# One product in place of two for the result of the feed-forward loop

### What is the reference?

```python
h = jax.nn.gelu(attended @ fc1_w.T + fc1_b, approximate=False)
cross_attended = h @ fc2_w.T + fc2_b
norm_cross = _layernorm(cross_attended, norm3_w, norm3_b)
self_attended = _attention(norm_cross, norm_cross, norm_cross, scale)
skip_connect = cross_attended + gamma1 * self_attended
return norm_F_L + gamma2 * skip_connect
```

### Which lines change?

The high parts of the factors are written twice into the staging tile: h at columns 0 to 4 and again at 8 to 12, the attended factor at columns 32 to 37 and again at 40 to 45. The matrix `back_all` holds the high part of `back` in its usual rows (0 to 4, 32 to 37, and the same 64 rows below, for the low parts of the factors), and the low part of `back` in rows 8 to 12 and 40 to 45. Two small DMAs put the low part there, once, ahead of the loop. One product over 128 rows then holds all three terms, and `result` has 4 products in a step where it had 8.

```diff
@@ result
-                            nc.tensor.matmul(out4_ps[b][:, tt, :], h5t[:, i, :], back_hi[:], start=True, stop=False)
-                            ins = nc.tensor.matmul(out4_ps[b][:, tt, :], h5t[0:64, i, :], back_lo[0:64, :], start=False, stop=True)
+                            ins = nc.tensor.matmul(out4_ps[b][:, tt, :], h5t[:, i, :], back_all[:], start=True, stop=True)
@@ attended_of
-                    nc.vector.tensor_copy(h5_stage[:, :, 0, 32:32 + RU], au[:]).then_inc(s["au_hi_out"], 1)
+                    twice = h5_stage[:, :, 0, 32:48].rearrange("p i (c r) -> p i c r", c=2)[:, :, :, 0:RU]
+                    nc.vector.tensor_copy(twice, au[:].unsqueeze(2).to_broadcast([P, L, 2, RU])).then_inc(s["au_hi_out"], 1)
@@ split_factors
-                    nc.gpsimd.tensor_copy(h5_stage[:, :, 0, 0:R], h5[:]).then_inc(s["h5_hi_out"], 1)
+                    twice = h5_stage[:, :, 0, 0:16].rearrange("p i (c r) -> p i c r", c=2)[:, :, :, 0:R]
+                    nc.gpsimd.tensor_copy(twice, h5[:].unsqueeze(2).to_broadcast([P, L, 2, R])).then_inc(s["h5_hi_out"], 1)
@@ final_layers, once
-        back_hi, back_lo = (sc.sb(n, [P, D], F16) for n in ("back_hi", "back_lo"))
+        back_all = sc.sb("back_all", [P, D], F16)
+        back_lo = sc.sb("back_lo", [64, D], F16)
+                        sp.wait_ge(s["back_lo_out"], 1)
+                        sp.dma_start(back_all[8:8 + R], back_lo[0:R]).then_inc(s["back_placed"], 16)
+                        sp.dma_start(back_all[40:40 + RU], back_lo[32:32 + RU]).then_inc(s["back_placed"], 16)
+                        sp.wait_ge(s["back_placed"], 32)
-                    nc.vector.tensor_copy(back_hi[:], back[:]).then_inc(s["set5"], 1)
+                    nc.vector.tensor_copy(back_all[:], back[:]).then_inc(s["set5"], 1)
                     dve.wait_ge(s["set5"], 4)
-                    nc.vector.tensor_tensor(back_lo[:], back[:], back_hi[:], ALU.subtract)
+                    nc.vector.tensor_tensor(back_lo[:], back[0:64], back_all[0:64], ALU.subtract).then_inc(s["back_lo_out"], 1)
```

More of the change, by code:

```diff
@@ L1319, in _, with streamed_layers @@
                 run(pool, emit)
-def streamed_layers(nc, weights, norm, consts, context, x2, out, ident, ident16, half_power, norms, w2_wide, fc1, b1_wide, quad, gram, back_hi, back_lo):
+def streamed_layers(nc, weights, norm, consts, context, x2, out, ident, ident16, half_power, norms, w2_wide, fc1, b1_wide, quad, gram, back_all):
     PB = 2
@@ L2091, in final_layers @@
         s = {n: sc.sem(n) for n in (
-            "consts_in", "pool_set", "set1", "set2", "set3", "set4", "set5", "ps1", "ps2", "ps3", "ps4", "ps5", "zero_out")}
+            "consts_in", "pool_set", "set1", "set2", "set3", "set4", "set5", "ps1", "ps2", "ps3", "zero_out", "back_lo_out", "back_placed")}
         with ExitStack() as inner:
@@ L2186, in final_layers @@
         streamed_layers(nc, ff, ff_norm, consts, context, x2, out, ident, ident16, half_power, (nw1, nb1, nw2, nb2), w2_wide, fc1, b1_wide,
-                        quad, gram, back_hi, back_lo)
+                        quad, gram, back_all)
 def constants():
```

### What did one profiled run look like?

One profiled execution on the slowest core, in us unless ns is written; L12 is line 12 of the kernel. 1 busy time (PEld: TensorE's weight loads), 2 busy tenths in 40 slices (PEclk: granted clock), 3 DMA queues, 4 the chain that ended last, 5 costly groups with the idle time before them and its releaser, 6 DMA issues. The chain is left out here.

```text
span 3380.6 us, 86763 instructions
## 1 busy us (share of the span) xinstructions
PE 3137.8 (93%) x32972; PEld 2135.0 (63%) x32972; DVE 2497.6 (74%) x4971; ACT 2030.7 (60%) x3683; POOL 1540.5 (46%) x1843
## 2 busy tenths in 40 slices
PE   4999999999998499999998399999999999999996
PEld 3666666666665377777776356666666666666664
DVE  4999999999997477787786366666666666666652
ACT  3888888888885366666665045444444554455543
POOL 4777777777775455555564012222222222222211
PEclk9999999999998799999999599999999999999996
DMA  1111111111110211111111200000000000000000
GB/s 50 36 33 33 37 36 33 33 40 33 33 34 20 63 52 59 59 55 56 59 59 42 73 26 23 30 30 30 30 30 30 30 30 30 24 30 24 17 14 26
DMA packets 81481, 125.11 MB, mean 37 GB/s; under 512 B 16471, under 2 KB 31404, under 8 KB 80684
## 3 DMA queue, kind: packets, MB, share of 16 engines
q1 hardware_dynamic: 81068, 119.55, 10.9%
HBM read 69.19 MB, written 50.33 MB: 35 GB/s over the span
## 5 line engine op out<-in xcount | busy, mean ns | idle before, releaser
L569 ACT ACTIVATE a_e<-a_scores_ps,a_score_mul 128x1024 f32<-128x1024 f32 x512 | 576.2, 1125 | 151.8 <-PE a_scores_ps L400 139.4
L681 DVE TENSOR_TENSOR a_p<-a_e,a_spread_ps 128x1024 uint8<-128x1024 f32 x512 | 598.2, 1211 | 21.5 <-PE a_spread_ps L427 14.5
L757 POOL TENSOR_TENSOR a_folded<-a_e 128x512 f32<-128x512 f32 x384 | 484.2, 1287 | 5.0 <-ACT a_e L569 3.7
L1747 ACT ACTIVATE ff_gate<-ff_g_ps,ff_bias_g 128x512 f32<-128x512 f32 x256 | 176.0, 687 | 472.2 <-PE ff_g_ps L242 469.9
L1806 DVE SCALAR_TENSOR_TENSOR ff_u<-ff_a_ps,ff_bias_a,ff_gate 128x512 f32<-128x512 f32 x256 | 191.3, 747 | 363.1 <-PE ff_a_ps L242 268.1
L1099 ACT ACTIVATE a_e<-a_scores_ps,a_score_mul 128x512 f32<-128x512 f32 x320 | 215.3, 693 | 134.4 <-PE a_scores_ps L1009 134.3
L1213 DVE TENSOR_TENSOR a_p<-a_e,a_spread_ps 128x512 uint8<-128x512 f32 x320 | 214.1, 687 | 94.5 <-PE a_spread_ps L1031 94.4
L242 PE MATMUL ff_out_ps<-ff_w_hi,ff_u_hi 128*128 128x256 f16 x1024 | 280.7, 274 | 0.0
L242 PE MATMUL ff_out_ps<-ff_w_lo,ff_u_hi 128*128 128x256 f16 x1024 | 280.3, 274 | 0.0
L242 PE MATMUL ff_out_ps<-ff_w_hi,ff_u_lo 128*128 128x256 f16 x1024 | 280.3, 274 | 0.0
L2046 POOL TENSOR_TENSOR ff_rstd<-ff_var_eps,l_half_power 128x4 f32<-128x4 f32 x32 | 32.3, 1010 | 442.1 <-DVE ff_var_eps L1792 442.1
(11 more groups left out here) (322 smaller groups left out, 8754.8 us busy)
## 6 DMA issues: line engine op xcount, KB each, us to landing
a_xs<-x_dram SPq DMA_DIRECT2D x64, 256.0 KB, 2.8
x<-a_y SPq DMA_DIRECT2D x64, 256.0 KB, 2.6
a_x_ring<-x SPq DMA_DIRECT2D x64, 256.0 KB, 2.7
x<-a_x_ring SPq DMA_DIRECT2D x64, 256.0 KB, 2.7
ff_x<-x SPq DMA_DIRECT2D x32, 512.0 KB, 3.6
out_dram<-ff_z_wide SPq DMA_DIRECT2D x32, 512.0 KB, 2.8
a_ctx<-ctx_dram SPq DMA_DIRECT2D x64, 77.0 KB
ff_ctx<-ctx_dram SPq DMA_DIRECT2D x32, 154.0 KB
```

The source lines that it names most:

```text
L569: nc.scalar.activation(e[:, j % 2, u], scores_ps, ACT.Exp, scale=score_mul[:, 0:1]).then_inc(s["exp_out"], 1)
L681: nc.vector.tensor_tensor(p_bytes[u], e[:, j % 2, u], spread_ps[u % 2][:].unsqueeze(2).to_broadcast([P, HU, TT, N]), ALU.mult).then_inc(s[ ...
L757: nc.gpsimd.tensor_tensor(folded[:, u], e[:, j % 2, u, :, 0], e[:, j % 2, u, :, 1], ALU.add).then_inc(s["fold_out"], 1)
L1747: nc.scalar.activation(gate[:, f % 2], g_ps[f % 2][:], ACT.Gelu, bias=bias_g[:, f:f + 1], scale=1.0 / (SZ * SW)).then_inc(s["gate_out"], 1)
```

### How long did it take before?

| | before |
|---|---|
| time, median of 3 runs | 3383.92 us (3381.97 to 3386.95) |
| the profiled execution | 3382.38 us, span 3380.6 us |
| busy share of the span | PE 93%, PEld 63%, DVE 74%, ACT 60%, POOL 46% |
| the chain that ended last, by engine | PE 34%, issue 4%, DVE 2%, POOL 2% |
| first and last start of the result products | 2084.8 us and 3369.7 us |
| from issue to landing of a store of a 256 KB tile | 2.6 us |

### What did the forecast say?

TensorE was taken to bound the last stage; 1.26 us a step over 28 to 32 steps takes off 35 to 40 us, the copies add at most 1 to 2 us, giving 3346 us, range 3337 to 3366.

### Faster or slower?

Change in run time: -1.6%.

| | before | after |
|---|---|---|
| median time | 3385.43 us (3381.97 to 3387.66, 4 runs) | 3329.72 us (3328.03 to 3331.33, 4 runs) |
| ratio, with 95% interval | | 0.9839 (0.9824 to 0.9855) |
| span of the profiled execution | 3380.6 us | 3328.3 us |
| TensorE matmuls | 32972 | 32844 |
| TensorE matmul busy | 3137.8 us | 3083.3 us |

The change takes 1.6% off. The 128 products gone are 0.4% of the matmuls. Of the 52.3 us between the two profiled spans, 49.9 us lie between the first and the last result product, so the gain was made where the change acts.

What follows compares the result with a forecast made beforehand.

Steps and rivals of the forecast that it cites:

- the main term: Result block in the last stage: a step loses 1.26 us on TensorE, 35 to 40 us over 28 to 32 steps.
- TensorE is the bound: Last stage: TensorE busy all of a 100 us stretch, VectorE 65 us, so time saved comes off nearly one for one.
- The eight products of a result block stood 0.21 us apart: Result block before: eight products take 1.70 us, neighbours' pitch 0.11 us; alternating 128 and 64 rows likely delays weight loads.
- Four products at the pitch of their neighbours: Result block after: four products of one shape take 0.44 us, so a step loses 1.26 us.
- That 28 to 32 steps count: Loop end: the last four results run without hidden-layer work around them, so 28 to 32 steps gain, 35 to 40 us.
- The step that failed: Last stage outside the result block: all taken to stay as it was, clock included, with no gain in the sum.
- The copies and DMAs that the change adds: High-part copies and set-up: bigger copies cost at most 1 to 2 us in all, the two DMAs nothing.
- The strongest way to lose: TensorE's waits for copies and factor chain grow 0.2 us a step, longer low clock: about 3390 us; slower: 0.02.

### Why the prediction missed low on the gain

The direction was right and so was the main term, but 3346 us was forecast with a range from 3337 to 3366, and 3329.72 us was measured.

**TensorE is the bound, so its saving comes off one for one: right.** In the last stage a step is the work from one result block (the result products of two samples) to the next. A step at full clock fell from 42.72 to 41.46 us, exactly the 1.26 us that the result block lost.

**The eight products of a result block stood 0.21 us apart, twice the pitch of their neighbours, because they alternated between 128 and 64 rows: right, and shown.** With the old eight products all made over 128 rows, the block took 0.88 us instead of 1.70, and the kernel 3353.7 us for 3384.4. So more than half of the gain needs no product removed: 0.82 of 1.26 us in a step. The same old products, laid in twos of a shape, took 1.28 us, and only the ones at a change of shape had the long pitch. The Trainium skill, "TensorE: Matmul & The Clock Gate", in the step-by-step account of part 2, says that a weight load is pulled ahead of running products when row groups don't conflict or when it goes to the background weight buffer. The trace agrees for loads of equal rows, which start one product early. Between 128 and 64 rows they are not pulled ahead: they start together with their own product, which comes 0.1 us late, and there the measurement decides.

**Four products at the pitch of their neighbours, 0.44 us a block: right** (2792.38 to 2792.82). **That 28 to 32 steps count, 35 to 40 us: too low.** All 32 did. The 26 full steps gave 1.26 us each, 32.8 us, and the last six, the end of the kernel included, 7.9 us together (0.8 to 1.6 us each; where the granted clock was 0.50 throughout, 1.39 us). The term is 40.7 us.

**The step that failed: everything but the block was taken to stay as it was, the clock too.** The prediction read a granted clock of 0.97 in a stretch of 100 us and spent it nowhere in the sum. It named a longer stretch at the low clock only as a way to lose. In fact that 0.97 is made of steps at 1.00 and steps at 0.96, where TensorE runs 3.4 us at half clock near the end of 2.8 us of small products or just behind it, and such a step is 1.28 us longer. After the change these steps were fewer, 7 for 14 of 26 in the profiled executions, which is 9.0 us. Without these 9.0 us the time would have been 3338.7 us, inside the range.

The spans of the two profiled executions differ by 52.3 us: 40.7 + 9.0 + 2.5 us that the loop reached its first result block earlier = 52.2 us. The 2.5 us are no work of the change as far as the traces show: 1.2 of them stand before any changed instruction, and in the two versions that changed only the old result products this block came 1.1 and 4.4 us later than in the kernel before. The medians differ by 55.7 us; of the remaining 3.6 us, 3.1 are that the profiled execution of before (3382.38 us) ran under its median and 0.5 that the one of after ran above its own. The forecast had a gain of 38 us. So the miss of 18 us is 9 us of clock, 3 us of the block's term, 2.5 us of an earlier start and some 3.6 us between profiled executions and medians.

Two runs bear on that reading of the clock. With the changed kernel's result products made four times over, a step was as long as before, 14 steps had a dip (such a fall of the clock) again, and the time was 3387.2 us, near that of the kernel before. With the eight small products of the hidden layer moved ahead of the first block of wide products, so that the small products no longer stood in one piece of 2.8 us, no step had a dip; but TensorE then waited 0.91 us in every step for a copy of ScalarE, and the time rose to 3339.2 us. That move changed the length of a step as well, so the splitting of the small products is the likely cause and not an isolated one.

Why steps of 41.46 us meet fewer dips than steps of 42.72 stays open: steps of 41.89 us had 11 of 26, of 42.31 us 16, of 42.77 us 14, so it is no matter of shorter being better. Each count is of one execution, and in 17 executions of the kernel before the mean granted clock went from 0.954 to 0.960. The Trainium skill, same page, part 1 on the clock gate, says that the activity monitor looks at a window that runs freely beside the program, so that the count of slow matmuls varies with its phase. The trace agrees in that in the changed kernel every fourth step had the dip, evenly, and that the same stretch of small products had one in some steps and none in others.

**The copies and DMAs that the change adds cost nothing that counts: right.** VectorE's copy went from 178 to 189 ns, GpSimd's from 206 to 221, and a step at full clock still fell by all that the block lost. The two DMAs were issued by 1879.1 us, and TensorE's set-up products ran to 1889.9. With the gain taken back by products that only repeat, and both still in place, the kernel stood at 1.001 of before.

**The strongest way to lose was priced too loosely.** Waits that grow by 0.2 us in each of 32 steps are 6.4 us. To end at 3390 us from a gain of 40 us, some 40 us more would have had to come from the clock, about 31 dips more at 1.28 us each; no full step was seen with more than one, and there are 26 of them.

**The main cause of the measured outcome** is thus the result block of TensorE, 1.70 us before and 0.44 us after in each full step (40.7 of 52.3 us over all 32 steps), of which the alternation of shapes is the greater part; second, seven steps fewer at a halved clock (9.0 us).

### What carries over to other kernels?

Read the cost of a product from the distance of starts, and compare it with neighbours of the same number of columns: two pitches for the same work can point to a held-up weight load. Here it was cheaper to run a product over all 128 rows, though its lower half adds nothing that is needed, than to change the row count for it. A mean granted clock just under 1.00 in a TensorE-bound loop is worth taking apart step by step: a change to the step can win or lose several us by how often the clock dips (9 us here), and a range should allow for both.

### What did the runs show of the hardware that was not expected?

- The granted clock fell to half in steps where TensorE was never idle (busy 43.99 of 43.99 us): each fall stood near the end of 24 float32 products of 4 and 8 columns, 2.8 us in one piece, or at most 1.2 us behind it. Some steps had it and others not, with the same products. In pieces of 0.9 and 1.7 us with 2.6 us of wide products between them they were followed by no fall in 26 steps.
- A fall of the clock costs the same each time, 1.28 us. It lasts 3.4 us, in which wide products take twice as long (0.43 us apart for 0.22); half of 3.4 us is 1.7. Against that stands a wait of 0.25 us for VectorE that a step at full clock has (42.72 long, 42.47 busy) and that is gone in a step with a fall. Some 0.2 us of the difference stay unexplained.
- A float16 product of 256 columns over 64 rows behind one over 128, and the other way round, starts 0.1 us later than behind one of equal rows, as long as its own weight load lasts (0.09 to 0.10 us).
